# Token mixing: low-rank products as 32-row and 64-row tiles side by side, and each spread of deviations as one product over 256 columns

**Trace summary.** How to read it: one execution, slowest core, us unless ns; L and a number is a source line. 1 busy time by engine, 2 the same in 40 slices (tenths; PEclk the granted TensorE clock), 3 DMA queues, 4 the chain that set the end, 5 groups by cost and what they waited for, 6 DMA issues and landing times.

```text
span 827.1 us, 10085 instructions
## 1 busy us (share of the span) xinstructions
PE 696.6 (84%) x4088; PEld 454.1 (55%) x4088; DVE 478.9 (58%) x641; ACT 317.9 (38%) x447; POOL 214.9 (26%) x239
## 2 busy tenths in 40 slices
PE   4598898789768889888789999888897897789986
PEld 2244446468635455545456774344475676666653
DVE  2526878854665646556614357288778455465452
ACT  2222131233326554545654443312302533565551
POOL 1141844321013121121113344148434210110100
PEclk9799996999968999999999999999966998799998
DMA  9500000000100000000000013000000000000000
GB/s 347 232 1 0 1 0 1 1 2 1 58 1 2 2 2 2 2 1 2 2 1 1 1 51 115 0 1 0 1 1 1 0 1 1 2 3 16 2 15 25
DMA packets 4693, 18.51 MB, mean 22 GB/s; under 512 B 1188, under 2 KB 2726, under 8 KB 3368
## 3 DMA queue, kind: packets, MB, share of 16 engines
q1 hardware_dynamic: 4648, 17.88, 5.7%
HBM read 16.56 MB, written 1.05 MB: 21 GB/s over the span
## 4 chain that ended last, share of the span: by engine, by line
PE 65%; DVE 25%; ACT 5%; issue 4%; DMA 1%; POOL 0%; DVEq 0%; SPq 0%; POOLq 0%; ACTq 0%
PE PS L591 6%; DVE mx L1235 5%; PE PS L446 5%; PE PS L447 4%; PE PS L797 4%; PE PS L810 4%; PE PS L780 3%; DVE PS L1064 3%; PE PS L755 3%; PE PS L715 3%; ACT probs L1492 2%; PE PS L614 2%; PE PS L508 2%; PE PS L452 2%; PE PS L705 2%
## 5 line engine op out<-in xcount | busy, mean ns | idle before, releaser
L1235 DVE TENSOR_REDUCE mx<-PS 128x2 f32<-128x1024 f32 (+1 forms) x96 | 117.0, 1219 | 70.6 <-PE PS L755 44.8
L1492 ACT ACTIVATE probs<-PS 128x1024 f32<-128x1024 f32 x96 | 98.2, 1023 | 32.9 <-PE PS L780 31.4
L1676 POOL CAST mxs<-mx 128x8 fp32r<-128x8 f32 x32 | 6.1, 191 | 261.7 <-DVE mx L1235 261.7
L780 PE MATMUL PS<-qst,kst 64*128 64x256 f32 x384 | 47.5, 325 | 17.9 <-ACT probs L1492 17.4
L780 PEld LDWEIGHTS PS<-qst,kst 64*128 64x128 f32 x384 | 31.3, 192 | 42.7 <-issue 24.4
L1610 POOL TENSOR_TENSOR xm<-xm,xaP 128x1024 f32<-128x1024 f32 x20 | 45.2, 2270 | 31.1 <-DVE xm L1034 31.1
L797 PE MATMUL PS<-probs,vp 128*32 128x256 f32 x768 | 52.1, 390 | 1.1 <-ACT probs L1492 1.1
L1064 DVE TENSOR_TENSOR PS<-PS,kS 128x512 f32<-128x512 f32 x64 | 43.5, 686 | 13.8 <-PE PS L568 13.7
L565 PE MATMUL PS<-vhi,sel 128*128 128x512 f32 x64 | 37.7, 589 | 15.2 <-DVE xc L1079 5.2
L755 PE MATMUL PS<-kst,qst 64*128 64x512 f32 x128 | 32.8, 506 | 20.4 <-DVE mx L1235 18.7
L446 PE MATMUL PS<-xm,wr 128*128 128x512 f32 x72 | 37.8, 607 | 5.3 <-DVE xm L1034 4.4
(11 more groups left out here) (205 smaller groups left out, 1556.3 us busy)
## 6 DMA issues: line engine op xcount, KB each, us to landing
wa<-in_wa SPq DMA_DIRECT2D x1, 3328.0 KB, 24.6
wr<-in_w SPq DMA_DIRECT2D x3, 1024.0 KB, 5.5
xm<-in_sel SPq DMA_DIRECT2D x1, 1536.0 KB, 11.4
wr<-in_w SPq DMA_DIRECT2D x1, 1280.0 KB, 14.1
wa<-in_wa SPq DMA_DIRECT2D x1, 1280.0 KB, 7.6
wr<-in_w SPq DMA_DIRECT2D x1, 1152.0 KB, 5.3
con<-in_con SPq DMA_DIRECT2D x1, 1041.0 KB, 8.3
X<-in_x SPq DMA_DIRECT2D x2, 512.0 KB, 5.2
```

The source lines that it names most:

```text
L780: last = mm(PS[:, e, i * SEQ:(i + 1) * SEQ], kst[rows, G % SLOTS, t, kt * P:(kt + 1) * P], qst[rows, G % SLOTS, t, :], start=True, stop=True)
L1235: v.tensor_reduce(out, got, AX_X, ALU.max).then_inc(s.max_ready, 1)
L1492: a(probs[:, G % 2, kk, t].rearrange("p e i q -> p e (i q)"), PS[:, 0:2, :], ACT.Exp)\
```

**Timings so far.**

| what | value |
|---|---|
| time, median of 3 runs | 825.27 us (824.38 to 835.6) |
| time of the profiled execution | 829.16 us |
| its span | 827.1 us |
| mean granted clock of TensorE | 0.935 of full speed |
| TensorE matmul busy | 696.6 us (84%), 4088 instructions |
| VectorE busy | 478.9 us (58%), 641 instructions |
| ScalarE busy | 317.9 us (38%) |
| share of the chain that ended last: TensorE, VectorE | 65%, 25% |
| second low-rank product (L508), 128x512 | 80 instructions, 37.3 us |
| VectorE's operation on each mix (L1034), 128x512 | 40, 28.2 us, mean 738 ns |

**Computes.**

```python
def _ln(x, w, b): ...                                   # over the channels
xa = _ln(x, ln1_w, ln1_b)
sx = shifted(xa) - xa                                   # the token before, less this one
xxx = jnp.tanh((xa + sx * maa_x) @ maa_w1)              # 256 -> 5 mixes x 32
xxx = xxx.reshape(b, l, 5, 32)
xxx = jnp.einsum('blfd,fde->blfe', xxx, maa_w2)         # each mix 32 -> 256
xm = xa[:, :, None] + sx[:, :, None] * (maa_stack + xxx)
xk, xw, xv, xr, xg = (xm[:, :, j] for j in range(5))
w = jnp.exp(-jnp.exp(time_decay + jnp.tanh(xw @ td_w1) @ td_w2))   # 256 -> 64 -> 256
r, k, v, g = xr @ Wr.T, xk @ Wk.T, xv @ Wv.T, silu(xg @ Wg.T)
# recurrence over the tokens, per head: s = k v + w s;  out = r (u k v + s)
og = (og - m) / jnp.sqrt(va + 1e-05)                    # each head of 8 channels
x1 = x + (og * gn_w + gn_b) * g @ Wo.T
xc = _ln(x1, ln2_w, ln2_b)
rr, kk = sigmoid(xr2 @ Wfr.T), square(relu(xk2 @ Wfk.T))
out = x1 + rr * (kk @ Wfv.T)
```

**Change tried.** The first low-rank product keeps one full output; its fifth mix is computed in four token blocks of 128 columns, each into its own 32 rows of a bank (32-column tiles). The tanh covers 512 + 128 columns. The second products of mixes 0 to 3 use only their 32 rows, mixes 0 and 1 alternating, then 2 and 3; the fifth mix is computed from the four blocks, each into its own bank, and waits until VectorE has read all eight products before. VectorE keeps its order. The decay's second product uses rows 0 to 63 for one chunk and 64 to 127 for the other, with the weights of both doubled. In `finish`, a new VectorE operation multiplies the inverse deviations with a block mask into a 256-column tile, so that one product over 256 columns (two for the heads, one for the layer norm) replaces eight and four over 64. The layer norms over whole halves keep the old form. The constants shrink by six blocks of 128 columns, less one block and four columns. The tables of places follow the new number of stages.

```diff
@@ -107,8 +107,8 @@
 AHEAD = 5
 
 
-PE_PROJECT = (0, 0, 1, 3, 5, 7, 9, 10, 12, 13, 14, 15)
-DVE_PROJECT = (0, 1, 4, 6, 6, 13, 14, 15)
+PE_PROJECT = (0, 1, 6, 7, 9, 10, 12, 13, 14, 15)
+DVE_PROJECT = (0, 1, 4, 5, 7, 13, 14, 15)
 POOL_PROJECT = (2, 3, 9, 10, 12)
 PE_FINISH = (0, 1, 3, 3, 4, 5, 7, 7, 8, 9, 9, 11, 11, 12, 14, 15)
 DVE_FINISH = (0, 1, 4, 4, 5, 7, 7, 7, 8, 10, 11, 11, 11, 12, 13, 15)
...
@@ -241,6 +242,10 @@
             n, col = CH * (b // HB), SEQ * (b % HB)
             return t[:, n:n + CH, col:col + SEQ]
 
+        def apart(b):
+
+            return xm[:, 4].rearrange("p c t -> p (c t)")[:, SEQ * b:SEQ * (b + 1)]
+
         def batch_rs(b):
             return rst[:, b // HB, SEQ * (b % HB):SEQ * (b % HB + 1)]
 
...
@@ -259,6 +264,10 @@
         def run(order, **stages):
             for name in order:
                 next(stages[name])
+
+        def mix_order(j, c):
+
+            return 2 * CH * (j // 2) + 2 * c + j % 2 if j < MIX - 1 else CH * (MIX - 1)
 
         def tok(t):
             return t.rearrange("p n (b t) -> p n b t", b=HB)
...
@@ -492,8 +501,12 @@
                 if hf == 0:
                     pe.wait_ge(s.ld_w0a if ly == 0 else s.ld_w1, 16)
                 pe.wait_ge(s.xin_ready, CH * (st + 1))
-                for m in range(2):
-                    last = over_channels(B + 2 + m, lambda kt: W("maa1", kt, m * P), lambda kt: xc[:, CH * hf + kt])
+                over_channels(B + 2, lambda kt: W("maa1", kt, 0), lambda kt: xc[:, CH * hf + kt])
+                for q in range(BLOCKS):
+                    for kt in range(CH):
+                        last = mm(PS[32 * q:32 * q + 32, B + 3, 0:P], W("maa1", kt, P, LORA),
+                                  xc[:, CH * hf + kt, q * P:(q + 1) * P], start=kt == 0, stop=kt == CH - 1,
+                                  skip_group_check=True)
                 last.then_inc(s.maa1_ready, 1)
 
             def projections(ly, hf):
...
@@ -501,14 +514,25 @@
                 pe.wait_ge(s.th_ready, st + 1)
                 if st == 0:
                     pe.wait_ge(s.ld_w0m, 16)
-                for i in range(MIX * CH):
-                    j, c = divmod(i, CH)
-                    if i >= 4:
-                        pe.wait_ge(s.dx_ready, MIX * CH * st + i - 3)
-                    mm(PS[:, B + i % 4, :], wr[:, WOFF["maa2"] + j * DIM + c * P:][:, 0:P], sq[:, CH * hf + j // 4],
-                       start=True, stop=True).then_inc(s.mix_ready, 1)
-                    if c == 1:
-                        yield
+                for pair in range(2):
+
+                    for c in range(CH):
+                        for j in (2 * pair, 2 * pair + 1):
+                            i, rows = CH * j + c, slice(LORA * j, LORA * (j + 1))
+                            if i >= 4:
+                                pe.wait_ge(s.dx_ready, MIX * CH * st + i - 3)
+                            mm(PS[:, B + i % 4, :], wr[rows, WOFF["maa2"] + j * DIM + c * P:][:, 0:P],
+                               sq[rows, CH * hf], start=True, stop=True).then_inc(s.mix_ready, 1)
+                    yield
+
+                pe.wait_ge(s.dx_ready, MIX * CH * st + CH * (MIX - 1))
+                for c in range(CH):
+                    for q in range(BLOCKS):
+                        rows = slice(LORA * q, LORA * (q + 1))
+                        last = mm(PS[:, B + q, c * P:(c + 1) * P], wr[rows, WOFF["maa2"] + 4 * DIM + c * P:][:, 0:P],
+                                  sq[rows, CH * hf + 1, 0:P], start=True, stop=True)
+                last.then_inc(s.mix_ready, 1)
+                yield
 
                 if hf == 0:
                     pe.wait_ge(s.ld_w0b if ly == 0 else s.ld_w1b, 16)
...
@@ -528,7 +552,8 @@
                 yield
                 pe.wait_ge(s.tw_ready, st + 1)
                 for c in range(CH):
-                    last = mm(PS[:, B + c, :], wr[:, WOFF["td2"] + c * P:][:, 0:P], rst[:, hf], start=True, stop=True)
+                    rows = slice(64 * c, 64 * c + 64)
+                    last = mm(PS[:, B + c, :], wr[rows, WOFF["td2"] + c * P:][:, 0:P], rst[rows, hf], start=True, stop=True)
                 last.then_inc(s.w_ready, 1)
                 yield
                 pe.wait_ge(s.r_kept, st + 1)
...
@@ -610,9 +635,7 @@
                 yield
                 pe.wait_ge(s.grstd_ready, ft + 1)
                 for c in range(CH):
-                    for q in range(BLOCKS):
-                        last = mm(PS[:, B, c * SEQ + q * n:c * SEQ + (q + 1) * n], K("head_pick", BLOCKS * c + q),
-                                  rs[:, n:2 * n], start=True, stop=True)
+                    last = mm(PS[:, B, c * SEQ:(c + 1) * SEQ], K("head_pick", c), apart(b), start=True, stop=True)
                 last.then_inc(s.grstd_spread, 1)
                 yield
                 if b == 0:
...
@@ -625,7 +648,8 @@
                 yield
                 norm_variance(l, part(sq, b), B + 1, n)
                 yield
-                norm_spread(l, PS[:, B, 0:SEQ], rs, n)
+                pe.wait_ge(s.rstd_ready, l + 1)
+                mm(PS[:, B, 0:SEQ], K("any_pick"), apart(b), start=True, stop=True).then_inc(s.rstd_spread, 1)
                 yield
                 pe.wait_ge(s.x2_ready, 2 * CH * ft + CH)
                 project(B + 1, "fk", part(xm[:, 2 * hf], b % HB)).then_inc(s.fk_ready, 1)
...
@@ -647,11 +671,10 @@
 
                 if ly == 0:
                     maa1(ly, 0)
-                    for stage in (project, project):
-                        next(stage)
+                    next(project)
                 else:
 
-                    for stage in (norm1, project, norm1, project, project, norm1, project, project, project):
+                    for stage in (norm1, project, norm1, project, norm1, project, project):
                         next(stage)
                 maa1(ly, 1)
                 to_end(project)
...
@@ -1030,9 +1053,13 @@
                     dve.wait_ge(s.g_ready, st)
                 for i in range(MIX * CH):
                     j, c = divmod(i, CH)
-                    dve.wait_ge(s.mix_ready, MIX * CH * st + i + 1)
-                    v.scalar_tensor_tensor(xm[:, j, c], PS[:, B + i % 4, :], vcol(ly, RWKV_VECS[3 + j], c),
-                                           sx[:, CH * hf + c], ALU.add, ALU.mult).then_inc(s.dx_ready, 1)
+                    dve.wait_ge(s.mix_ready, (CH * (MIX - 1) + 1) * st + mix_order(j, c) + 1)
+                    if j < MIX - 1:
+                        got, shape = PS[:, B + i % 4, :], lambda t: t
+                    else:
+                        got, shape = PS[:, B:B + 4, c * P:(c + 1) * P], lambda t: t.rearrange("p (q t) -> p q t", q=BLOCKS)
+                    v.scalar_tensor_tensor(shape(xm[:, j, c]), got, vcol(ly, RWKV_VECS[3 + j], c),
+                                           shape(sx[:, CH * hf + c]), ALU.add, ALU.mult).then_inc(s.dx_ready, 1)
                     if c == 1:
                         yield
                 dve.wait_ge(s.k_kept, st + 1)
...
@@ -1090,8 +1117,17 @@
                 dve.wait_ge(s.gmean_ready, ft + 1)
                 v.tensor_tensor(part(vv, b), part(vv, b), by_chunk(B), ALU.subtract).then_inc(s.gcentred, 1)
                 yield
+
+                def set_apart(signal):
+                    v.tensor_tensor(apart(b).rearrange("p (q x) -> p q x", q=BLOCKS),
+                                    rs[:, n:2 * n].unsqueeze(1).to_broadcast([P, BLOCKS, n]),
+                                    K("blocks", 0, BLOCKS).unsqueeze(2).to_broadcast([P, BLOCKS, n]),
+                                    ALU.mult).then_inc(signal, 1)
+
                 dve.wait_ge(s.gstd_ready, ft + 1)
-                v.reciprocal(rs[:, n:2 * n], rs[:, 0:n]).then_inc(s.grstd_ready, 1)
+                v.reciprocal(rs[:, n:2 * n], rs[:, 0:n]).then_inc(s.ginverse_ready, 1)
+                dve.wait_ge(s.ginverse_ready, ft + 1)
+                set_apart(s.grstd_ready)
                 yield
                 dve.wait_ge(s.grstd_spread, ft + 1)
                 for c in range(CH):
...
@@ -1109,7 +1145,10 @@
                 dve.wait_ge(s.x1_ready, ft + 1)
                 norm_centre(l, part(xc, b), part(X, b), PS[:, B, 0:SEQ], SEQ)
                 yield
-                norm_inverse(l, rs, n)
+                dve.wait_ge(s.std_ready, l + 1)
+                v.reciprocal(rs[:, n:2 * n], rs[:, 0:n]).then_inc(s.inverse_ready, 1)
+                dve.wait_ge(s.inverse_ready, ft + 1)
+                set_apart(s.rstd_ready)
                 yield
                 norm_scale(l, part(xc, b), PS[:, B, 0:SEQ], SEQ)
                 yield
...
@@ -1363,7 +1402,8 @@
             def lora(ly, hf):
                 st, B = HALVES * ly + hf, 4 * hf
                 act.wait_ge(s.maa1_ready, st + 1)
-                a(half(sq, hf), PS[:, B + 2:B + 4, :], ACT.Tanh).then_inc(s.th_ready, 1)
+                a(half(sq, hf).rearrange("p c t -> p (c t)")[:, 0:HT + P],
```

(23 more changed lines are left out.)

**Predicted.** TensorE and VectorE were taken to limit the token-mixing layers in turns, VectorE beside the recurrence. Savings of 7, 5, 3, 3 and under 1 us (constants' load) summed to about 18 us, giving 807 us, range 797 to 817.

**Effect.** Change in run time: +0.55%.

The changed kernel takes 835.91 us (median of 20 runs, 830.46 to 843.33), the kernel before 833.81 us in 20 runs made beside them. The ratio is 1.0055, with a 95% interval of 1.0028 to 1.0082: a small, clear loss where a gain was forecast.

A forecast was written before the change was run, and what follows sets the result against it.

The forecast's parts named there:

- Spreads: Spreads of deviations in layer ends: some 12 us of TensorE chain saved, 5 us of VectorE operations added; net 7 us.
- First product and tanh: First low-rank product in token mixing: smaller instructions and a tanh over 640 columns instead of 1024 save 5 us.
- Decay product: The decay's product in token mixing halves, saving 3 us.
- Second product: Second low-rank product: pairs halve sixteen instructions, VectorE's ten operations then lead, fifth mix waits; 3 us saved over four stages.
- The rival: VectorE's new operations absorb the spreads' gain, fifth mix's wait eats pairs' gain; 8 us left, 817 us; within 2%: 0.42.

**Why the prediction was wrong.**

The forecast was 807 us, 797 to 817, on a sum of 18 us saved; the measured time is 835.91 us and a loss of half a per cent. The 18 us were taken off 825.27 us, the median of three runs. In the 20 runs made beside the changed kernel the kernel before took 833.81 us, so 8.5 of the 28.9 us that the forecast is off are the value it started from. The other 20 are a saving that did not come and a small loss.

**Main cause.** The new schedule of the mixes costs more than any of the cheaper products gives. With the spreads changed alone the kernel took 825.19 us. With the products put back to full size, but in the new order and places, with the fifth mix waiting until VectorE had read the eight products before it (and the decay's 64-row pair), it took 842.31 us: 17 us, or 16 by the ratios to the kernel before run beside each (0.9941 and 1.013). With that wait relaxed to the two banks that the fifth mix overwrites it took 837.07 us, ratio 1.0022. So the wait is 5 us by the medians and 9 by the ratios, and the alternating order with the merged, moved stages 12 or 7, even with the pair's saving of 3.7 us inside. In the profiled executions, beside the spreads alone, the kernel with the relaxed wait is 11.2 us longer. Of these, 3.8 and 4.1 us lie between the recurrence's first scan and the attention's first reduction, in the two layers (149.0 us became 152.9, and 146.3 became 150.4). VectorE sets the pace beside the recurrence, 19.22 of 20 us busy before, and each time it waits for a product the recurrence stops: its waits there rose from 1.1 us to 5.9 in the changed kernel, and the stretch from the recurrence's first product to the decay's grew from 20.4 to 27.1 us and, in the later layer, 24.2.

**Second cause, the granted clock.** It is in part inside the first. Its mean over the runs fell from 0.931 to 0.899. Between runs of the kernel before, 0.943 went with 824.45 us and 0.919 with about 836.5, so 0.01 of clock goes with about 5 us (an estimate from these runs; 16 us for the fall). By the same estimate some 6 of the schedule's 17 us go with its lower clock (0.934 with the spreads alone, 0.921 with full products in the new order); why the schedule lowers it was not tried. The mixes' 32-row tiles bring the clock down further: with the whole change but these products over 128 rows the clock was 0.916 and the time 832.85 us, less than the changed kernel's 835.91 though TensorE had more work. With the products all in one 32-row group, as long at full clock but never side by side, it was 0.882 and 851.36 us. In the old order, beside the spreads alone, 32 rows took it from 0.934 to 0.917. In the changed kernel the clock stands at half from 73.4 to 97.3 us, where it was full before. It fell before the first 32-row product of that stretch began (73.84 us), and TensorE had been as busy as in the kernel before (12.04 us of the 13.4 from 60 on, in both). So this one fall can't be put down to these products; what is said of the cause rests on the means of whole kernels. Of the clock the Trainium skill says ("TensorE: Matmul & The Clock Gate", Part 1) that activity releases the throttle and that there are two levels. The trace agrees on the levels: the stretches here are at 1.00 or 0.50, except where one holds a change. On activity it is mixed: with full products in the new order the clock fell at 91 us, while TensorE stood idle for 2.2 us, but in the changed kernel it fell at 73.4 us with no idle time that the kernel before lacks.

**Point by point.**

- Spreads, forecast as 7 us net: right. TensorE's part shrank by 15.5 us (22.2 + 9.8 to 11.2 + 5.3; forecast 17), the sixteen VectorE operations took 9.7 us and not 6.4, and with the spreads alone the kernel gained 5 us (ratio 0.9941, interval 0.9906 to 0.9976, which is 2 to 8 us). In the profiled executions the stretches from the recurrence's first scan to the attention's first reduction are 2.2 and 5.2 us shorter. But the attention of the second layer, which the change doesn't touch, is 5.6 us longer (from its first to its last reduction 184.1 us at a mean clock of 0.95 before, 189.7 at 0.90 with the spreads alone).
- First product and tanh, forecast as 5 us: not measured alone. Small tiles for the first product and the fifth mix together took the kernel from 842.31 to 832.85 us, 9.5 us. The first product's own busy time fell from 21.1 us before to 15.4 in the changed kernel, which is in line with the forecast.
- Decay product, forecast as 3 us: right. Over 128 rows instead of the 64-row pair the kernel took 3.7 us more.
- Second product, forecast as 3 us saved over four stages: this step failed. The prediction wrote that VectorE's ten operations "then lead, and the fifth mix now waits for all eight", and still booked a gain. It priced products and not the order: some 17 us of schedule were nowhere in the sum. The side-by-side pairs, which do take less of TensorE's time at full clock, were no gain either: the changed kernel took 3.1 us more than with the same products over 128 rows, and its clock was lower (0.899 against 0.916). The intervals of these two ratios overlap, so it isn't sure that the pairs cost time, but a saving of 3 us is ruled out.
- The rival, that VectorE's new operations absorb the spreads' gain and the fifth mix's wait eats the pairs' gain, was half right. The spreads' gain stayed. The wait did eat the pairs' gain, but it cost 5 to 9 us where the rival gave it 3, and the order's 7 to 12 us were in no term; so the rival stopped at 817 us. The clock was in no term.

The steps from run to run: 825.19 (spreads) + 17.1 (schedule, decay pair) - 9.5 (small first product and fifth mix) + 3.1 (32-row pairs) = 835.9 us. They add up by construction, as each run differs from the next by one step; what the sum shows is their sizes. The Trainium skill warns ("TensorEngine Tiling (Array Packing)", Performance Considerations, PSUM Bottleneck) that tiling speeds up TensorE but not the reading of PSUM. The trace agrees: VectorE's operation that reads each mix's product takes 28.2 us in all, before and after.

**What stays open.** The 7 to 12 us of order and places were not parted further: alternating two mixes, merging two stages into one and moving the fifth mix right ahead of the decay's product came together in every run. How the 17 us part between wait and order is known only to some 4 us. In the attention of the second layer, which the change doesn't touch, the changed kernel takes 190.7 us at a mean clock of 0.90 where the one trace of the kernel before has 184.1 at 0.95; how far the change causes that was not tried.

**What to carry to other kernels.**

Where two engines feed each other, each working through its own program in order, and one of them is full, price the order first: for each operation of the full engine, which product must it wait for now, and what stands queued ahead of that product. Cheaper products on the engine that isn't full buy little there if the full one then has to wait for them. A bank layout that makes a product wait for all reads before it can cost more than the product: in the old order the wait cost 9 to 11 us, and all sixteen instructions of the fifth mix take about 7.5 (their share of the 37.3 us before). Before counting on small row tiles, compare the mean granted clock of a run with and without them: here the time that the tiles saved went with the lower clock. And take the starting value from more than three runs when they spread as widely as the gain that is forecast.

**What the runs showed of the hardware.**

- Products of 32 rows by 512 columns lowered the mean granted clock from 0.916 to 0.882 when nothing else of the schedule changed (the values did), and from 0.934 to 0.917 in the old order. In the first case the products' median went from 592 to 1052 ns, while the shortest took 587.
- Side by side, eight 32-row instructions took 1.99 us at full clock (from 30.42 and from 555.39 us on), and eight of 128 rows 3.68 us at full clock. At half clock eight of the pairs' instructions took 3.78 us, so there the side-by-side gain was just what the clock took; the eight behind them, which must wait for VectorE's reads, took 5.68.
- VectorE's 256-column product with two broadcast operands took about 425 ns in eleven of sixteen cases, but up to 1145 ns (mean 608). The other five began while a product of GpSimd was running, and each ended 0.28 us behind it: the first from 136.41 to 137.55 us, with GpSimd's from 136.01 to 137.27.
